# Copying the blocks' last sums by ScalarE and GpSimd instead of DMA, and starting the projection steps at quad 6

### Which function is being tuned?

```python
xl = (x @ Wl).reshape(n, H, D)                      # n 1250, H 4, D 64
...
p = jnp.exp(e - m[dst])
denom = jax.ops.segment_sum(p, dst, num_segments=n)
alpha = p / (denom[dst] + 1e-16)
out = jax.ops.segment_sum(alpha[..., None] * xl[src], dst, num_segments=n)
out = out.reshape(n, HID)                           # HID 256
return out @ W_up                                   # 256 -> 1024
```

### Which lines change?

ScalarE copies the slices of the first 16 blocks, four ahead of each of the quads 0 to 3, and GpSimd those of the other 24; both read the index into a register and use it as an address in on-chip memory. VectorE normalises the first 16 blocks at quad 4 and the other 24 at quad 8, and splits `W_up` at quad 6. Steps begin at quad 6 and come every 3.5 quads, the last (step 12) at quad 48 instead of 49. The load of the next layer's weights stands behind quad 6.

```diff
-        FIRST = 16
-        STEPS = [FIRST + 11 * k // 4 for k in range(NT + 3)]
-        MINE = 12
+        FIRST = 6
+        STEPS = [FIRST + 7 * k // 2 for k in range(NT + 3)]
+        MINE = 16
...
         @block.sync
             for m in range(LQ):
-                if m < MINE:
-                    n = nc.sync.value_load(last[0:1, m:m + 1], min_val=0, max_val=LS - 1)
-                    sp.dma_start(tab[:, m, :], hist[:, bass.ds(n, 1), :].rearrange("p n d -> p (n d)")).then_inc(s_tab, 16)
...
                 if m == FIRST:
-                    sp.wait_ge(s_tab, 16 * MINE)
-                    sp.wait_ge(s_tab_g, 16 * (NS - MINE))
+                    sp.wait_ge(s_tab, MINE)
+                    sp.wait_ge(s_tab_g, NS - MINE)
...
         @block.gpsimd
             for s in range(MINE, NS):
                 n = nc.gpsimd.value_load(last[0:1, s:s + 1], min_val=0, max_val=LS - 1)
-                pool.dma_start(tab[:, s, :], hist[:, bass.ds(n, 1), :].rearrange("p n d -> p (n d)")).then_inc(s_tab_g, 16)
+                nc.gpsimd.tensor_copy(tab[:, s, :], hist[:, bass.ds(n, 1), :].rearrange("p n d -> p (n d)")).then_inc(s_tab_g, 1)
...
         @block.scalar
             for m in range(LQ):
+                if m < MINE // 4:
+                    for s in range(4 * m, 4 * m + 4):
+                        n = nc.scalar.value_load(last[0:1, s:s + 1], min_val=0, max_val=LS - 1)
+                        nc.scalar.activation(tab[:, s, :], hist[:, bass.ds(n, 1), :].rearrange("p n d -> p (n d)"), ACT.Copy).then_inc(s_tab, 1)
...
-                if m == FIRST - 4:
+                if m == FIRST - 2:
                     act.wait_ge(s_w, 32)
                     nc.scalar.activation(wu_hi[:, :, :], wu[:, :, :], ACT.Copy).then_inc(s_whi, 1)
...
         @block.vector
+            def normed(g0, g1):
+                some = slice(8 * g0, 8 * g1)
+                link(nc.vector.tensor_scalar(den[:, some], tab[:, some, DH], 1e-16, None, ALU.add))
+                link(nc.vector.reciprocal(den[:, some], den[:, some]))
+                for g in range(g0, g1):
+                    cut = slice(8 * g, 8 * g + 8)
+                    nc.vector.tensor_tensor(tab[:, cut, 0:DH], tab[:, cut, 0:DH], den[:, cut].unsqueeze(2).to_broadcast([P, 8, DH]), ALU.mult).then_inc(s_norm, 1)
...
-                if m == FIRST - 3:
-                    dve.wait_ge(s_tab, 16 * MINE)
-                    dve.wait_ge(s_tab_g, 16 * (NS - MINE))
...
+                if m == FIRST - 2:
+                    dve.wait_ge(s_tab, MINE)
+                    normed(0, MINE // 8)
+                if m == FIRST + 2:
+                    dve.wait_ge(s_tab_g, NS - MINE)
+                    normed(MINE // 8, NT // 2)
+                if m == FIRST:
                     dve.wait_ge(s_whi, 1)
                     nc.vector.tensor_tensor(wu_lo[0:DH, :, :], wu[0:DH, :, :], wu_hi[0:DH, :, :].bitcast(F32), ALU.subtract).then_inc(s_wlo, 1)
```

### Where does the old version spend its time?

How to read it: one execution, slowest core, us unless ns; L and a number is a source line. 1 busy time by engine, 2 the same in 40 slices (tenths; PEclk the granted TensorE clock), 3 DMA queues, 4 the chain that set the end, 5 groups by cost and what they waited for, 6 DMA issues and landing times. The chain is left out here.

```text
span 2821.1 us, 38191 instructions
## 1 busy us (share of the span) xinstructions
PE 2423.2 (86%) x13088; PEld 1880.4 (67%) x13088; DVE 1641.0 (58%) x2865; ACT 999.2 (35%) x1999; POOL 1126.6 (40%) x1041
## 2 busy tenths in 40 slices
PE   2565666636899979799999999999999999989999
PEld 2464555513354467676788888888888887778887
DVE  7997999876731179535110034445544888877421
ACT  0321555424544374321121133334333544332310
POOL 0676777620074088100377523322332666500000
PEclk7686888758999989899999999999999999999999
DMA  3002555534354322343222245555554667655124
GB/s 104 1 29 78 150 147 147 106 98 128 103 140 122 120 60 78 109 154 114 84 90 95 78 153 164 162 170 155 160 168 147 191 180 225 180 215 195 34 90 133
DMA packets 199894, 356.75 MB, mean 126 GB/s; under 512 B 39067, under 2 KB 100242, under 8 KB 199574
## 3 DMA queue, kind: packets, MB, share of 16 engines
q1 hardware_dynamic: 147392, 223.40, 23.8%
q0 software_dynamic: 51232, 128.44, 17.6%
q10 hardware_dynamic: 1078, 2.47, 0.5%
HBM read 256.53 MB, written 96.15 MB: 125 GB/s over the span
## 5 line engine op out<-in xcount | busy, mean ns | idle before, releaser
L1916 PE MATMUL bank<-r_w_hi,r_hT_hi 128*128 128x512 f32 x1600 | 633.0, 396 | 6.8 <-PE bank L1918 5.6
L1918 PE MATMUL bank<-r_w_hi,r_hT_lo 128*128 128x512 f32 x1600 | 624.1, 390 | 0.0
L1917 PE MATMUL bank<-r_w_lo,r_hT_hi 128*128 128x512 f32 x1600 | 623.5, 390 | 0.0
L1660 POOL DMA_INDIRECT r_got<-t_y,r_meta x352 | 351.9, 1000 | 498.1 <-PE bank L1887 354.6
L1916 PEld LDWEIGHTS bank<-r_w_hi,r_hT_hi 128*128 128x128 f32 x1600 | 300.8, 188 | 74.8 <-issue 12.7
L1789 DVE SCALAR_TENSOR_TENSOR r_got<-r_got,r_weigh,r_g_hi 128x512 fp32r<-128x512 f32 x352 | 248.9, 747 | 167.7 <-ACT r_g_hi L1695 167.4
L1918 PEld LDWEIGHTS bank<-r_w_hi,r_hT_lo 128*128 128x128 f32 x1600 | 300.8, 188 | 63.6
L1917 PEld LDWEIGHTS bank<-r_w_lo,r_hT_hi 128*128 128x128 f32 x1600 | 301.2, 188 | 59.0
L1297 POOL DMA_INDIRECT t_list<-rec,cell x160 | 219.5, 1372 | 289.9 <-issue 193.1
L1745 DVE TENSOR_TENSOR r_w_lo<-r_stage,r_w_hi 128x512 fp32r<-128x512 f32 x160 | 108.2, 692 | 362.3 <-ACT r_w_hi L1678 361.9
L1684 ACT ACTIVATE r_y<-bank 128x512 f32<-128x512 f32 x160 | 95.5, 597 | 610.7 <-PE bank L1918 610.7
(11 more groups left out here) (397 smaller groups left out, 4373.4 us busy)
## 6 DMA issues: line engine op xcount, KB each, us to landing
t_y<-r_y SPq DMA_DIRECT2D x160, 256.0 KB
r_stage<-in_L_gnn_weight_dram SPq DMA_DIRECT2D x128, 256.0 KB
t_tiles<-u_pairs SPq DMA_DIRECT2D x52, 320.0 KB, 2.7
a_c_in<-t_tiles SPq DMA_DIRECT2D x128, 130.0 KB
m_xrq<-t_xr SPq DMA_DIRECT2D x208, 64.0 KB
t_x<-x SPq DMA_DIRECT2D x20, 512.0 KB, 5.0
t_counts<-a_c_out SPq DMA_DIRECT2D x64, 100.0 KB
q_p<-t_counts SPq DMA_DIRECT2D x10, 640.0 KB
```

Source lines behind the costliest of these rows:

```text
L1660: pool.indirect_dma_start(out=got[:, slot, :].bitcast(F32), out_offset=None, in_=t[f"y{f}"][:, :], in_offset=bass.IndirectOffsetOnAxis(ap= ...
L1916: nc.tensor.matmul(ps[s % 4][:, :], hT_hi[:, k, rows], w_hi[:, k, :], start=(k == 0), stop=False)
L1917: nc.tensor.matmul(ps[s % 4][:, :], hT_hi[:, k, rows], w_lo[:, k, :], start=False, stop=False)
L1918: last = nc.tensor.matmul(ps[s % 4][:, :], hT_lo[:, k, rows], w_hi[:, k, :], start=False, stop=(k == KD - 1))
```

### How long did it take before?

| | |
|---|---|
| time before, median of 3 runs | 2827.92 us (2824.99 to 2829.53) |
| profiled execution, its own time | 2822.78 us |
| span of the profile | 2821.1 us |
| the projection stage in it | about 602 to 770 us |
| 52 quads: ScalarE's evictions (L1002) | 71.7 us busy |
| 52 quads: VectorE's one-hots (L1026, L1029) | 84.3 us busy |
| TensorE busy, 630 to 640 us, granted clock | 4.24 of 10 us, 0.50 |
| TensorE busy, 700 to 710 us, granted clock | 9.24 of 10 us, 1.00 |

### What did the forecast say?

Transfers were taken to bound the stage up to 666 us, then TensorE. Quad 10 near 643 us against quad 20 at 665.8 us gave 23 - 13, about 10 us, less 2 us for half clock: 2820 us, between 2812 and 2829 us.

### Did it help?

The kernel now needs 0.65% less time.

The changed kernel takes 2808.98 us, the median of five runs (2807.2 to 2812.99), against 2829.53 us (2824.99 to 2836.04) for five runs of the kernel before. The ratio is 0.9935, with a 95% interval of 0.9922 to 0.9948, or about 18 us less (15 to 22 us). The profiled executions' spans are 2821.1 us before and 2806.6 us after, 14.5 us apart. The two medians are 20.5 us apart; this study takes the ratio of the runs, and the 18 us it gives. The prediction was 2820 us, between 2812 and 2829 us.

A forecast was written before the change was run, and what follows sets the result against it.

The forecast's parts named there:

- The two first waits go: Start of the stage: without 40 small transfers, ScalarE's 7.53 us wait for stores and VectorE's 7.82 us for slices should go.
- 16 slices take ScalarE 13 us, so quad 6 is evicted by 630 us: ScalarE from 603 us: slices 13 us, seven evictions 10 us, the split's first half 4 us, giving 630 us.
- Stores come back 12.6 us after the load's issue, so quad 10 is evicted near 643 us: Behind quad 6: weight load issued at 630 instead of 653 us, stores back 12.6 us later, quad 10 evicted near 643.
- From there ten more quads are left, 13 us: After quad 10, against quad 20 before: same turns and projections left, plus ten more quads, 13 us.
- 2 us off because TensorE runs its first steps at half clock: TensorE's first steps in the stage: run at half clock, so 2 us is taken off the gain of about 10 us.
- The way to the other side: copies at registers' addresses of 1.5 to 2 us: GpSimd's and ScalarE's copies take 1.5 to 2 us, not 0.8; kernel ends near 2835 us; chance of slower 0.13.

### Why was the prediction wrong?

The main cause of the measured outcome: TensorE's dense work, ten projections of 5.3 us and their turns, begins much earlier, since the slices are in `tab` earlier and the steps are placed where TensorE used to stand idle. The first projection begins at 641.64 us, and TensorE is busy over 9 us of every 10 from 640 us instead of 670 us. Of the 16.1 us that this part of the stage is shorter in the profile, 14.5 us are idle time of TensorE (43.5 us before, 29.0 us after). Each half of the change makes about half of the gain of 18 us: with the copies alone (steps, normalisation and load at their old quads) the kernel took 2817.76 us, with the early steps alone (slices by DMA again) 2818.51 us, against 2827.56 us before in the same rounds. These two gains, 9.8 and 9.1 us, add up to the gain of the whole change within their intervals, so neither part needs the other.

The prediction had the direction right, and that TensorE bounds the late part of the stage; its sum was too small. Three terms of it failed: 16 slices on ScalarE at 13 us, which took 7.3 us; a wait of 12.6 us for stores behind the next layer's weight load, which didn't come; and 2 us for the lower clock, which cost nothing against the kernel before. The forecast was a gain of 8 us, to 2820 us, and the kernel took 2808.98 us.

Point by point:

- *The two first waits go.* Right. ScalarE's wait for the first store fell from 7.53 to 0.27 us and VectorE's for the slices from 7.82 to 2.59 us. The first is mostly filled rather than removed: the store of quad 0 lands only 1.8 us sooner, and ScalarE copies slices meanwhile. With transfers of the same bytes put back that nobody but GpSimd waits for, that store landed at its old time again and the stage grew by 2.3 us (3.3 us in the profile, with 1 us of a fall of the clock in it); by the timed runs, 2815.75 us, that kernel lost 2 to 7 us. The prediction called everything up to 666 us transfers. It passed over 8.0 us, from 638.91 to 646.93 us before, in which VectorE normalised the slices and split `W_up` and ScalarE waited for it by way of TensorE.
- *16 slices take ScalarE 13 us, so quad 6 is evicted by 630 us.* Mis-sized, a part of the miss. From 603.69 to 615.24 us ScalarE did the 16 slices and three evictions of 1.4 us, so the slices cost about 7.3 us. A slice was priced as a register load of 0.57 us, which was the gap between two of GpSimd's DMA issues, plus a copy of 0.25 us, an estimate with no row behind it. The copy is 0.26 us, but the gap before it is mostly 0.38 us, and the first of four slices behind an eviction follows it without a gap. That its register is loaded while the eviction runs would explain it; no run shows it. Quad 6 was out at 624.4 us instead of 630 us, and the weight load was issued 5.1 us sooner than forecast.
- *Stores come back 12.6 us after the load's issue, so quad 10 is evicted near 643 us.* This step failed in its mechanism. The load was issued at 624.88 us, and quad 10 was evicted from 636.18 us, 11.3 us later, with no wait for a store before it. What ScalarE waited for in between was TensorE, which waited for VectorE, busy with the split of `W_up` (4.42 us) and the second normalisation (2.4 us), for which the sum had no term. That 11.3 us is so near 12.6 us is luck. The 12.6 us was read from one place of the kernel before, where 2.6 MB met stores of quads coming every 1.4 us. With the load back behind quad 16, but the steps early, the wait was 1.17 us.
- *From there ten more quads are left, 13 us.* Right. From quad 10's eviction to the table load behind the last eviction it took 751.42 - 636.18 = 115.2 us; before, from quad 20's, 768.19 - 665.81 = 102.4 us. The difference is 12.9 us.
- *2 us off because TensorE runs its first steps at half clock.* Wrong as a difference. Two turns ran at the lower clock, in 1.93 and 1.98 us instead of 1.09 us, but so did two before (1.98 and 1.97 us). No projection did in either kernel: the granted clock was 1.00 in the stretch from 640 us, in which the first one began. In the two stretches ahead of it TensorE was busy 5.4 and 6.8 us of 10, at a granted clock of 0.67 and 0.72.
- *The way to the other side: copies at registers' addresses of 1.5 to 2 us.* It didn't come. GpSimd did 24 slices in 17.2 us, 0.74 us from one to the next where the forecast had 0.9 us, and had finished by 619.4 us, ten microseconds before VectorE asked. Some of its copies took longer than others: the profile has 0.237 us at the shortest and 0.912 us at the longest for the same copy. The Trainium skill, page "SBUF — State Buffer", section "Who interferes with whom", says that VectorE in its fast two-port modes, or with two operands in on-chip memory, contends with a GpSimd instruction that reads on-chip memory, over a port pair that the two share. The spread of these copies beside VectorE's one-hots agrees with that, but no run here isolates it.

The sum, with measured terms: quad 10 out at 636.2 us where quad 20 was out at 665.8 us, 29.6 us, less 12.9 us for ten more quads, less 0.7 us for the earlier start of the stage: 16.0 us, against 16.3 us read from the stage's ends. The prediction had 23 - 13 - 2 = 8 us. Of the 8 us that the stage gained beyond it, about 5 us are the slices' price, 2 us the clock and 1.3 us the time from the load's issue to quad 10, 11.3 us for another reason instead of 12.6 us.

What stays open: the timed gain is 18 us (15 to 22 us) and the stage in the profiles gives 16.3 us; the spans outside the stage scatter by 5 us among the profiles, so the rest isn't attributed. How much of the slices' part is their traffic, which slows the stores, and how much their lateness isn't settled in the kernel before; with the early steps the lateness alone set 8 us. Whether the two portions of the normalisation matter by themselves, and what the number of packets adds to the slices' bytes, wasn't tried.

### What carries over to other kernels?

In this kernel a queue that issued both small moves and stores made each late for the other: with the slices by DMA and early steps SyncE needed about 1.1 us to issue each slice, the store of quad 2 went out 8 us after its counts were ready, and VectorE stood 12.59 us for the last slice. Here small on-chip moves at run-time addresses cost ScalarE and GpSimd well under a microsecond each, and those that filled a wait for a store cost nothing. The wait behind a large load wasn't a constant of that load (6.48, 5.69, 1.17 us and none in four kernels): ask at what pace the stores come where it will stand. When a change moves the start of the bottleneck engine's dense work, compare the same work item before and after (here quad 20 and quad 10) and count what is left behind it; that part of the sum held to 0.1 us.

### What did the runs show of the hardware that I had not expected?

- A copy of 128x65 at a register's address took 0.26 us on ScalarE, with mostly 0.38 us from one copy to the next, which includes the register load; the first copy after an eviction of another tile followed it without a gap.
- In three profiles of six the granted clock fell from 2.4 to 1.2 GHz for a while in the middle of TensorE's dense work, though the engine had been busy over 9 us of every 10. It cost 3.8 us in one (0.68 and 0.64 in two stretches of 10 us), almost half of what the early steps are worth, and 1.0 and 1.5 us in the two others. Differences of a few microseconds between single profiles have to be cleared of this, or read from timed runs.
- Transfers between two places in on-chip memory, 1.33 MB in 10 transfers issued by GpSimd, put back the landing of the first store to HBM by 2.3 us, 0.4 us of it by a later issue, although nothing but GpSimd depended on them (16.6 us into the stage instead of 14.3 us, one profile each). A load of `W_up` (2.1 MB) was in flight in both; what it costs that store wasn't tried.
- Issuing the DMA of one 128x65 slice took about 1.1 us: SyncE issued four in 4.1 to 4.7 us, and GpSimd, in the kernel before, its 28 between 603.39 and 636.99 us.
